# A transformer layer on eight cores: new instruction orders, a new bank plan and fewer unread matmuls

## Chip, cores and metric

The kernel runs on the eight NeuronCores of one Trainium2 chip. Each core computes one sequence of the batch and never talks to the others. The metric is device time in microseconds of the slowest core; smaller is better. Engines are named as in the profile: PE is TensorE (matmul), DVE VectorE, ACT ScalarE, POOL GpSimd, SP SyncE, which issues all DMAs.

## The reference

Input x has shape (8, 512, 128). One pre-norm layer is applied:

```
h = layernorm(x)
q, k, v = h Wq^T, h Wk^T, h Wv^T            # 16 heads of 8
x = x + softmax(causal(q k^T / sqrt(8))) v Wo^T
h = fp4(layernorm(x))
g = silu(h fp4(w_gate)^T) * (h fp4(w_up)^T)  # 352 wide
x = x + fp4(g) fp4(w_down)^T
```

`fp4` quantises blocks of 16 along the last axis: the scale is the block's largest magnitude over 6, and each value is rounded to the nearest of 0, 0.5, 1, 1.5, 2, 3, 4 and 6 times the scale.

## The kernel before

One core holds 512 tokens as four query tiles of 128 (index i, 0 to 3). Heads stand in four groups g of four heads. Each engine has its own instruction list, written out by hand in the strings of `ORDER` (line 63 on): a word is a step, its numbers are tile, pair of heads (ap), group (g0) or half (f). An engine takes its list strictly in turn; semaphores tie the lists together.

Attention. `XT0` transposes the normalised input and `XD0` drains it; `PQ` projects q and k, `HI` and `LW` split them into a high and a low fp32r part, `RP4` places them for 32-row matmuls, and `LO` copies them to SBUF (`stk`), on ACT or on DVE. `V`/`VD` make v. `S4.i.g0` computes scores of all four heads in a group or two: a mask matmul (line 712), then the products (732). `M.i.ap.g0` on DVE takes the negated row maximum (660). `SH` splits the maxima, `T` transposes them (851), `TD` drains. `E` and `E4` compute the scores again, transposed and shifted by the maxima (712, 745, 753), `X` on ACT takes the exponential into one of `PT_SLOTS` buffers (564), `PV` multiplies by v (889), `OD` drains, `OT` transposes back, `NO` on DVE divides, `ONT`/`OND` transpose again, `OA` and `OP` add x and project (912, 917).

FFN, for each tile. `AD` takes statistics (678), `CE` centres; the x_ steps quantise: absmax, scale, inverse, nudged, quotient, binade, rounder, rounded, rest, quantised; `XT`/`XTD` transpose, `G` and `U` are gate and up (930), `SI` takes Tanh (tiles 0, 1) or Silu (tiles 2, 3), `GT` and `HM` form the product, the h_ steps quantise that, `HT`/`HTD` transpose, `DA` and `DN` are the down projection on top of the residual (945, 946, 953), `YD` drains, and SP stores (`OUT`). The weights go through w_ steps of the same kind, and `WT`/`W`. Whether a step runs on DVE, POOL or ACT follows from the list it stands in. On POOL and for weights, rounding takes a separate `rounder` step.

`BANK` gives each PSUM use its bank or banks, in order of use. Before PE writes a bank it waits until the last earlier use there has been read (`claim`, line 322, with `emptied`, line 284). `B.n.w` are n unread matmuls of w columns (line 782), written to the bank of the step that follows; nothing reads them. DMAs: x in two halves and the weights at the start, one store for each tile at the end, all issued by SP.

## Time and profile before

| | us |
|---|---|
| median of 3 runs | 89.69 (89.63 to 89.85) |
| the profiled execution | 89.77 |
| its span, slowest core | 88.0 (the eight cores 85.9 to 88.0) |
| busy: PE, DVE, ACT, POOL | 75.9, 63.1, 42.3, 34.6 |

The page shows the span in 40 equal slices; a digit is the busy share of a slice in tenths, and PEclk is TensorE's granted clock in tenths of full speed:

```profile
PE   0697999589999999999989999999999978677660
PEld 0234885456766677777767866756976767446440
DVE  5754577996784997889955669587955986868900
ACT  6701348010645585641587675588959823033021
POOL 6972000030304699994102387205569873000000
PEclk9999999999999999999999999999999999999999
```

PE's digits stay at 9 from the third microsecond on to about 72 and fall in the last 16; DVE's vary; POOL has its two blocks at 28 to 42 (weights) and 58 to 72 (quantising).

### The profile page before, as it was taken

The numbers are of one execution on the slowest core, as the hardware profiler recorded it, in microseconds if no ns is written. First come the engines' busy times: TensorE is split into PE (matmuls) and PEld (weight loads), VectorE is DVE, ScalarE is ACT, GpSimd is POOL, SyncE is SP. The second block draws the span as 40 slices with busy tenths as digits, with TensorE's granted clock in tenths as the row PEclk, the third lists the DMA queues.
The fourth block names the chain that finished last, engine by engine and source line by source line (L and its number), as shares of the span: only waits on it lengthen the run. The fifth ranks groups of instructions, "written<-read, shape, count | busy, mean of one in ns | idle before, by whom it ended". The sixth has DMA issues, their size and how long they took to land.

```text
span 88.0 us, 2432 instructions; the slowest of 8 cores (85.9 to 88.0 us)
## 1 busy us (share of the span) xinstructions
PE 75.9 (86%) x944; PEld 54.6 (62%) x944; DVE 63.1 (72%) x140; ACT 42.3 (48%) x79; POOL 34.6 (39%) x86
## 2 busy tenths in 40 slices
PE   0697999589999999999989999999999978677660
PEld 0234885456766677777767866756976767446440
DVE  5754577996784997889955669587955986868900
ACT  6701348010645585641587675588959823033021
POOL 6972000030304699994102387205569873000000
PEclk9999999999999999999999999999999999999999
DMA  1584000000000000000000000000000000000000
GB/s 31 150 164 161 0 0 0 0 0 7 4 0 4 7 0 0 0 7 0 0 0 7 0 7 4 0 0 7 0 0 7 0 0 30 30 0 7 30 0 30
DMA packets 1563, 1.53 MB, mean 17 GB/s; under 512 B 144, under 2 KB 1424, under 8 KB 1552
## 3 DMA queue, kind: packets, MB, share of 16 engines
q1 hardware_dynamic: 1552, 1.38, 5.9%
q8 instruction: 8, 0.13, 0.6%
q14 instruction: 3, 0.02, 0.1%
HBM read 1.11 MB, written 0.26 MB: 16 GB/s over the span
## 4 chain that ended last, share of the span: by engine, by line
PE 63%; DVE 15%; POOL 11%; issue 4%; ACT 3%; POOLq 1%; DVEq 0%
PE ps L782 11%; PE ps L712 9%; PE ps L889 7%; PE ps L745 6%; PE ps L732 6%; PE ps L753 5%; PE ps L798 3%; PE ps L930 3%; POOL h_sum L373 2%; DVE h_binade L369 2%; PE ps L851 2%; POOL h_quotient L367 2%; PE ps L822 2%; PE ps L917 2%; DVE h_binade L371 1%
## 5 line engine op out<-in xcount | busy, mean ns | idle before, releaser
L564 ACT ACTIVATE pt<-ps 128x1024 f32<-128x1024 f32 (+2 forms) x24 | 20.8, 882 | 12.8 <-PE ps L753 12.8
L660 DVE TENSOR_REDUCE negmax<-ps 128x2 f32<-128x768 f32 (+3 forms) x24 | 24.0, 1042 | 4.0 <-PE ps L732 3.8
L782 PE MATMUL ps<-identb 128*128 128x256 bf16 (+1 forms) x75 | 13.9, 317 | 3.9 <-POOL maskt L475 3.0
L782 PEld LDWEIGHTS ps<-identb 128*128 128x128 bf16 x75 | 6.9, 103 | 8.6 <-issue 3.0
L889 PE MATMUL ps<-pt,vaug 128*32 128x128 f32 x320 | 11.0, 276 | 0.2
L889 PEld LDWEIGHTS ps<-pt,vaug 128*32 128x32 f32 x320 | 8.1, 109 | 2.2 <-issue 1.7
L348 POOL CAST shift<-negmax 128x8 fp32r<-128x8 f32 x8 | 1.5, 192 | 17.2 <-DVE negmax L660 17.2
L753 PE MATMUL ps<-stk 32*128 32x128 f32 x160 | 7.9, 257 | 0.0
L753 PEld LDWEIGHTS ps<-stk 32*128 32x128 f32 x160 | 7.7, 186 | 0.2
L745 PE MATMUL ps<-shT,sel 4*128 4x128 f32 (+3 forms) x64 | 7.6, 390 | 0.0
L712 PE MATMUL ps<-maskb,identb 128*128 128x128 bf16 (+1 forms) x48 | 5.7, 237 | 0.9 <-DVE negmax L660 0.9
L712 PE MATMUL ps<-maskt,identb 128*128 128x128 bf16 (+1 forms) x48 | 6.3, 238 | 0.0
L732 PE MATMUL ps<-stk 32*128 32x256 f32 (+3 forms) x64 | 5.7, 389 | 0.0
L524 ACT ACTIVATE shT<-ps 128x128 fp32r<-128x128 f32 x8 | 2.2, 277 | 7.2 <-PE ps L851 7.2
L745 PEld LDWEIGHTS ps<-shT,sel 4*128 4x128 f32 x64 | 3.9, 182 | 2.5 <-issue 1.7
L953 PE MATMUL ps<-wdT,hqT 128*128 128x128 f32 x24 | 3.6, 288 | 1.5 <-ACT hqT L524 1.5
L515 POOL TENSOR_SCALAR yveps<-ymv 128x1 f32<-128x1 f32 x4 | 0.8, 192 | 10.4 <-DVE ymv L680 10.4
L712 PEld LDWEIGHTS ps<-maskb,identb 128*128 128x128 bf16 x48 | 3.6, 100 | 1.8 <-DVE negmax L660 1.0
L712 PEld LDWEIGHTS ps<-maskt,identb 128*128 128x128 bf16 x48 | 3.5, 97 | 1.7 <-issue 1.0
L953 PEld LDWEIGHTS ps<-wdT,hqT 128*128 128x128 f32 x24 | 3.0, 191 | 2.2 <-ACT hqT L524 2.2
L798 PE MATMUL ps<-xnT,wa 128*128 128x256 f32 x8 | 3.9, 606 | 0.6 <-ACT xnT L524 0.6
L524 ACT ACTIVATE hqT<-ps 128x384 f32<-128x384 f32 x4 | 2.0, 491 | 4.2 <-PE ps L938 4.1
(130 smaller groups left out, 142.6 us busy)
## 6 DMA issues: line engine op xcount, KB each, us to landing
wraw<-w_ffn SPq DMA_DIRECT2D x1, 576.0 KB, 5.7
xs<-x SPq DMA_DIRECT2D x2, 128.0 KB, 2.8
wa<-w_attn SPq DMA_DIRECT2D x2, 128.0 KB, 3.5
out<-ys SPq DMA_DIRECT2D x4, 64.0 KB, 1.5
```

The lines of the kernel that those rows point to most:

```text
L524: return nc.scalar.activation(dst, src, ACT.Copy)
L564: nc.scalar.activation(pt[:, slot(i, g0), 2 * ap:2 * ap + 2, 0:w], ps[:, b0:b1 + 1:b1 - b0, 0:w], ACT.Exp, scale=SCALE).then_inc(e_done, 1)
L660: nc.vector.tensor_reduce(negmax[:, i, 2 * ap:2 * ap + 2, g0:g0 + n], ps[:, b0:b1 + 1:b1 - b0, 0:n * w].rearrange("p b (n w) -> p b n w", ...
L712: nc.tensor.matmul(ps[:, b, 0:n * w].rearrange("p (n w) -> p n w", n=n)[:, :, w - P:w], identb[:, :], mask[:, :].unsqueeze(1).to_broadcast ...
L732: mm = nc.tensor.matmul(ps[:, b, gl * w:(gl + 1) * w], stk[r:r + VW, 0, g0 + gl, i * P:(i + 1) * P], stk[r:r + VW, 1, g0 + gl, 0:w], start ...
L745: nc.tensor.matmul(ps[:, b, gl * w:(gl + 1) * w].rearrange("p (j q) -> p j q", q=P), sel[r:r + 4, (g0 + gl) % 2, :], shT[r:r + 4, i, g0 // ...
L753: mm = nc.tensor.matmul(ps[:, b, o:o + P], stk[r:r + VW, 1, g0 + gl, j * P:(j + 1) * P], stk[r:r + VW, 0, g0 + gl, i * P:(i + 1) * P], sta ...
L782: nc.tensor.matmul(dst, identb[:, :], identb[:, :].unsqueeze(1).to_broadcast([P, width // P, P]), start=first, stop=True, skip_group_check ...
L798: nc.tensor.matmul(ps[:, b, 0:HS], wa[:, side, :], xnT[:, HS * f:HS * (f + 1)], start=True, stop=True).then_inc(projected, 1)
L889: last = nc.tensor.matmul(ps[VW * a:VW * (a + 1), b, g // PAIR * P:(g // PAIR + 1) * P], vaug[:, j, G * g + a, :], pt[:, slot(i, g0), a, o ...
L930: nc.tensor.matmul(ps[:, b, 0:F], xqT[:, i, :], (wgT if name == "G" else wuT)[:, 0:F], start=True, stop=True).then_inc(chain[i], 1)
L953: last = nc.tensor.matmul(ps[:, b, 0:D], hqT[:, i, f * P:(f + 1) * P], wdT[:, f, :], start=False, stop=(f == FT - 1), skip_group_check=True)
```

## The change

The lists of PE, ACT, DVE and POOL are written anew, and so is the table of banks; the list of SP stays. On PE the unread matmuls between 14 us and the tail fall from 37 to 1, those of the tail from 29 to 8; the nine at the start stay. RP4.0 goes ahead of PQ.1.0, and V.1 comes much later. The first scores are those of tile 0, and transposed scores of tiles 2 and 3 run ahead of the PV steps of tile 2. ACT takes LO.0.3, LO.1.1 and LO.1.3 from DVE and gives it LO.1.0 and w_rounder.2. DVE takes from POOL x_quotient.0 and .2, x_quantised.1 and .2, w_quantised.1, w_rest.0, SH.3.1 and h_quantised.1, and gives it x_quantised.3 and h_quantised.2. Exponentials have eight slots instead of six. A wait on a bank of `E` can now be for a single bank: `e_done` counts two for each `X`, and a step `XS` for one bank is defined; none of the lists holds one.

```diff
 WIDE = (2, 2, 1, 1)
-PT_SLOTS = 6
+PT_SLOTS = 8
 SILU = (2, 3)
 KEPT = (3,)
 ORDER = {
     "pe":
-        "B.9.512 XT0.0 PQ.0.0 PQ.0.1 XT0.1 V.0 PQ.1.0 V.1 RP4.0 PQ.1.1 B.1.256 S4.1.0 B.3.256 S4.0.2 S4.1.2 B.6.256 "
-        "T.0.1 B.1.256 S4.0.0 B.2.256 E.0.0.2 B.1.256 E.0.1.2 RP4.1 PV.0.3 PV.0.2 T.0.0 S4.2.0 B.5.256 E.0.0.0 E.0.1.0 "
-        "S4.2.2 PV.0.0 PV.0.1 T.1.1 T.1.0 B.2.256 E.1.1.0 S4.2.3 B.5.256 E.1.1.2 S4.3.0 B.2.256 WT.2 E.1.0.0 B.3.256 "
-        "S4.2.1 B.2.256 E.1.0.2 B.1.256 S4.3.1 PV.1.0 PV.1.2 PV.1.3 T.2.0 S4.3.3 WT.0 T.2.1 PV.1.1 T.3.0 E4.2.3 OT.1 "
-        "OA.1 OT.0 B.3.256 ONT.1 E4.2.2 OP.1 ONT.0 PV.2.3 E4.2.0 OA.0 OP.0 WT.1 PV.2.2 E4.2.1 PV.2.0 S4.3.2 XT.1 "
-        "PV.2.1 G.1 E4.3.0 OT.2 OA.2 U.1 ONT.2 T.3.1 XT.0 OP.2 E4.3.3 G.0 U.0 E4.3.1 PV.3.3 PV.3.0 E4.3.2 DA.1 XT.2 "
-        "PV.3.1 G.2 U.2 PV.3.2 HT.1 DA.0 OT.3 OA.3 DN.1 ONT.3 HT.0 OP.3 DN.0 DA.2 B.13.256 XT.3 G.3 U.3 HT.2 DN.2 "
-        "B.16.256 HT.3 DN.3 ",
+        "B.9.512 XT0.0 PQ.0.0 PQ.0.1 XT0.1 V.0 RP4.0 PQ.1.1 S4.0.0 S4.0.2 S4.1.0 T.0.0 PQ.1.0 E.0.1.0 T.0.1 E.0.0.0 "
+        "RP4.1 S4.1.2 E.0.1.2 S4.3.0 E.0.0.2 T.1.0 B.1.256 T.1.1 S4.2.0 E.1.1.2 E.1.1.0 S4.2.2 E.1.0.0 E.1.0.2 S4.2.3 "
+        "PV.0.2 PV.0.3 PV.0.0 PV.1.1 S4.3.1 PV.1.0 PV.1.3 T.2.1 PV.0.1 PV.1.2 S4.2.1 E4.2.3 OT.1 OT.0 S4.3.3 T.2.0 "
+        "ONT.0 V.1 ONT.1 OA.0 OP.0 E4.2.2 T.3.0 OA.1 OP.1 E4.2.1 E4.3.1 E4.2.0 PV.2.1 WT.1 PV.2.2 S4.3.2 WT.0 PV.2.0 "
+        "XT.0 PV.2.3 E4.3.0 XT.1 OT.2 G.0 U.0 ONT.2 T.3.1 OA.2 OP.2 G.1 U.1 E4.3.3 E4.3.2 PV.3.1 PV.3.0 PV.3.3 PV.3.2 "
+        "XT.2 WT.2 OT.3 OA.3 DA.1 ONT.3 OP.3 HT.1 G.2 DA.0 DN.1 U.2 B.1.256 HT.0 XT.3 G.3 U.3 DN.0 B.4.256 HT.2 DA.2 "
+        "DN.2 B.2.256 HT.3 B.1.256 DN.3 ",
     "act":
-        "XD0.0 HI.0.0 XD0.1 HI.0.1 HI.1.0 VD.1 VD.0 LO.0.0 HI.1.1 LO.0.2 TD.0.1 X.0.0.2 X.0.1.2 LO.1.0 LO.1.2 TD.0.0 "
-        "X.0.0.0 X.0.1.0 TD.1.0 OD.0 TD.1.1 w_rounder.2 w_rounder.1 X.1.1.0 w_rounder.0 X.1.1.2 W.2 X.1.0.0 X.1.0.2 "
-        "TD.2.0 W.0 TD.2.1 OD.1 TD.3.0 X.2.0.3 X.2.1.3 OND.1 X.2.1.2 OND.0 X.2.0.2 X.2.1.0 W.1 X.2.0.0 X.2.1.1 X.2.0.1 "
-        "XTD.1 OD.2 SI.1 X.3.1.0 OND.2 TD.3.1 XTD.0 X.3.0.0 X.3.0.3 X.3.1.3 SI.0 X.3.1.1 X.3.0.1 X.3.0.2 XTD.2 X.3.1.2 "
-        "SI.2 OD.3 HTD.1 YD.1 OND.3 HTD.0 YD.0 XTD.3 SI.3 HTD.2 YD.2 HTD.3 YD.3 ",
+        "XD0.0 HI.0.0 HI.0.1 VD.0 XD0.1 LO.0.0 LO.0.2 HI.1.1 LO.0.3 TD.0.0 HI.1.0 X.0.1.0 TD.0.1 X.0.0.0 LO.1.1 LO.1.2 "
+        "LO.1.3 X.0.1.2 X.0.0.2 TD.1.1 TD.1.0 X.1.1.2 X.1.1.0 X.1.0.0 w_rounder.0 X.1.0.2 TD.2.1 OD.0 OD.1 X.2.1.3 "
+        "X.2.0.3 OND.0 TD.2.0 OND.1 VD.1 w_rounder.1 X.2.0.2 X.2.1.2 TD.3.0 X.2.0.1 X.2.1.1 X.3.0.1 X.3.1.1 X.2.0.0 "
+        "X.2.1.0 W.0 W.1 XTD.0 OD.2 X.3.1.0 SI.0 XTD.1 OND.2 X.3.0.0 TD.3.1 SI.1 X.3.0.3 X.3.1.3 X.3.1.2 X.3.0.2 OD.3 "
+        "OND.3 XTD.2 W.2 HTD.1 SI.2 YD.1 XTD.3 HTD.0 SI.3 YD.0 HTD.2 YD.2 HTD.3 YD.3 ",
     "dve":
-        "ST.0 ST.1 AG.0 ST.3 ST.2 AG.1 XN.1 XN.0 XN.3 XN.2 w_absmax LW.0.0 LW.0.1 w_scale w_inverse LW.1.0 LO.0.1 "
-        "LO.0.3 LW.1.1 M.1.0.0 M.0.1.2 M.0.0.2 M.1.1.0 M.1.1.2 M.0.0.0 M.0.1.0 M.1.0.2 LO.1.1 LO.1.3 M.2.0.0 M.2.1.0 "
-        "w_nudged M.2.1.2 w_binade.2 w_binade.1 M.2.0.2 w_binade.0 M.2.0.3 M.2.1.3 M.3.1.0 M.3.0.0 M.2.0.1 M.2.1.1 "
-        "M.3.0.1 M.3.1.1 M.3.0.3 M.3.1.3 NO.1 NO.0 AD.1 CE.1 x_absmax.1 x_scale.1 x_inverse.1 x_nudged.1 AD.0 CE.0 "
-        "x_absmax.0 x_binade.1 x_rounder.1 x_scale.0 x_inverse.0 x_nudged.0 x_binade.0 x_rounder.0 M.3.0.2 M.3.1.2 "
-        "NO.2 GT.1 HM.1 AD.2 CE.2 x_absmax.2 x_scale.2 x_inverse.2 x_nudged.2 h_absmax.1 h_scale.1 h_inverse.1 "
-        "x_binade.2 x_rounder.2 GT.0 h_nudged.1 HM.0 h_absmax.0 h_binade.1 h_rounder.1 h_scale.0 h_inverse.0 "
-        "h_nudged.0 h_binade.0 h_rounder.0 HM.2 h_absmax.2 NO.3 h_scale.2 h_inverse.2 h_quotient.2 AD.3 h_binade.2 "
-        "CE.3 x_absmax.3 x_scale.3 x_inverse.3 x_nudged.3 x_quotient.3 x_binade.3 x_rounded.3 x_rest.3 x_quantised.3 "
-        "h_rounded.2 h_rest.2 h_quantised.2 HM.3 h_absmax.3 h_scale.3 h_inverse.3 h_quotient.3 h_binade.3 h_rounded.3 "
-        "h_rest.3 h_quantised.3 ",
+        "ST.0 ST.1 AG.0 ST.3 XN.1 XN.0 ST.2 AG.1 XN.2 XN.3 LW.0.0 LW.0.1 w_absmax LO.0.1 w_scale w_inverse LW.1.1 "
+        "M.0.1.0 M.0.0.0 M.0.0.2 M.0.1.2 M.1.0.0 LW.1.0 M.1.1.0 LO.1.0 w_nudged M.1.1.2 M.1.0.2 M.3.1.0 M.3.0.0 "
+        "M.2.1.0 M.2.0.0 w_binade.2 w_binade.1 M.2.0.2 M.2.1.2 w_binade.0 w_rounder.2 M.2.1.3 M.2.0.3 M.3.1.1 M.3.0.1 "
+        "M.2.1.1 M.2.0.1 NO.0 NO.1 M.3.1.3 AD.0 CE.0 M.3.0.3 x_absmax.0 AD.1 CE.1 x_scale.0 x_absmax.1 x_inverse.0 "
+        "x_scale.1 x_inverse.1 x_nudged.0 x_nudged.1 x_quotient.0 w_quantised.1 x_binade.1 x_binade.0 w_rest.0 "
+        "x_rounder.0 x_rounder.1 M.3.1.2 x_quantised.1 M.3.0.2 SH.3.1 NO.2 GT.0 HM.0 AD.2 CE.2 x_absmax.2 GT.1 HM.1 "
+        "h_absmax.1 x_scale.2 h_scale.1 h_absmax.0 x_inverse.2 x_nudged.2 h_scale.0 h_inverse.1 x_quotient.2 "
+        "h_nudged.1 x_binade.2 h_inverse.0 x_rounder.2 h_nudged.0 h_binade.1 x_quantised.2 h_rounder.1 h_binade.0 "
+        "h_rounder.0 NO.3 h_quantised.1 AD.3 CE.3 x_absmax.3 x_scale.3 x_inverse.3 x_nudged.3 x_quotient.3 x_binade.3 "
+        "x_rounded.3 x_rest.3 HM.2 h_absmax.2 h_scale.2 h_inverse.2 h_quotient.2 h_binade.2 h_rounded.2 HM.3 h_rest.2 "
+        "h_absmax.3 h_scale.3 h_inverse.3 h_quotient.3 h_binade.3 h_rounded.3 h_rest.3 h_quantised.3 ",
     "pool":
-        "HZ ZR PL.0.0 PL.0.1 R0.0 PL.1.0 PL.1.1 R0.1 VO SH.0.1 SH.1.0 SH.0.0 SH.1.1 w_quotient.2 w_quotient.1 "
-        "w_quotient.0 w_rounded.2 w_rest.2 w_quantised.2 w_rounded.1 w_rest.1 w_quantised.1 SH.2.1 w_rounded.0 "
-        "w_rest.0 SH.2.0 w_quantised.0 SH.3.0 RS.1 x_quotient.1 RS.0 x_rounded.1 x_rest.1 x_quotient.0 x_quantised.1 "
-        "x_rounded.0 x_rest.0 x_quantised.0 SH.3.1 RS.2 x_quotient.2 x_rounded.2 x_rest.2 x_quantised.2 h_quotient.1 "
-        "h_rounded.1 h_quotient.0 h_rest.1 h_quantised.1 h_rounded.0 h_rest.0 h_quantised.0 RS.3 ",
+        "ZR R0.0 PL.0.0 R0.1 PL.0.1 PL.1.0 PL.1.1 SH.0.0 SH.0.1 SH.1.0 w_quotient.2 VO w_quotient.0 HZ SH.1.1 "
+        "w_quotient.1 w_rounded.2 w_rest.2 SH.2.1 SH.2.0 w_rounded.0 SH.3.0 RS.0 w_rounded.1 RS.1 w_rest.1 "
+        "x_quotient.1 w_quantised.2 w_quantised.0 x_rounded.0 x_rest.0 x_quantised.0 x_rounded.1 x_rest.1 RS.2 "
+        "h_quotient.1 x_rounded.2 x_rest.2 h_quotient.0 h_rounded.1 h_rest.1 h_rounded.0 RS.3 h_rest.0 h_quantised.0 "
+        "x_quantised.3 h_quantised.2 ",
     "sp": "OUT.1 OUT.0 OUT.2 OUT.3",
 }
 BANK = {
-    "XT0.0": "7", "PQ.0.0": "0", "PQ.0.1": "1", "XT0.1": "2", "V.0": "7", "PQ.1.0": "6", "V.1": "5",
...
+    "XT0.0": "7", "PQ.0.0": "0", "PQ.0.1": "1", "XT0.1": "7", "V.0": "6", "RP.0.0": "5", "RP.0.1": "4",
+    "E.0.0.0": "45", "RP.1.0": "0", "RP.1.1": "1", "RP.1.2": "2", "RP.1.3": "3", "S.1.0.2": "45", "S.1.1.2": "67",
+    "HT.0": "0", "XT.3": "6", "G.3": "6", "U.3": "4", "HT.2": "6", "DN.2": "7", "HT.3": "6",
...
 }
             return max(PVS.index((i, g)) for g in range(g0, g0 + WIDE[i])) + 1
 
 
-        def emptied(name, *at):
+        def emptied(bank, name, *at):
             if name == "XT0":
                 return xnT_ready, number("act", "XD0", *at)
             if name == "PQ":
...
             if name == "T":
                 return shift_drained, number("act", "TD", *at)
             if name == "E":
-                return e_done, number("act", "X", *at)
+                return e_done, exponentials(*at, banks("E", *at).index(bank))
             if name == "OT":
                 return chain[at[0]], done("o_normalised", *at)
             if name == "ONT":
...
             for bank in banks(name, *at):
                 before = [use for use in BANK_USES[:mine] if bank in banks(use[0], *use[1])]
                 if before:
-                    pe.wait_ge(*emptied(before[-1][0], *before[-1][1]))
+                    pe.wait_ge(*emptied(bank, before[-1][0], *before[-1][1]))
 
         def bits(ap):
             return ap.bitcast(I32)
...
             eng.tensor_copy(pairs[:, :, :, 0].bitcast(F32R), source).then_inc(shift_ready[i, gh], 1)
             engine.wait_ge(shift_ready[i, gh], 1)
             eng.tensor_tensor(pairs[:, :, :, 1], source, pairs[:, :, :, 0], ALU.subtract).then_inc(shift_ready[i, gh], 1)
+
+        def exponentials(i, ap, g0, a):
+
+            n = 0
+            for name, at in steps("act"):
+                n += {"X": PAIR, "XS": 1}.get(name, 0)
+                if (name, at) in (("X", (i, ap, g0)), ("XS", (i, ap, g0, a))):
+                    return n
 
         def placings(f, g):
 
...
                 elif name == "K":
                     i, ap, g0 = at
                     n, w = WIDE[i], P * (i + 1)
-                    pool.wait_ge(e_done, number("act", "X", i, ap, g0))
+                    pool.wait_ge(e_done, max(exponentials(i, ap, g0, a) for a in range(PAIR)))
                     diag = pt[:, slot(i, g0), 2 * ap:2 * ap + 2, 0:n * w].rearrange("p a (n w) -> p a n w", n=n)[:, :, :, w - P:w]
                     nc.gpsimd.affine_select(out=diag, in_=diag, compare_op=ALU.is_ge, fill=0.0, base=0,
                                             pattern=[[0, 2], [0, n], [1, P]], channel_multiplier=-1).then_inc(mask_done, 1)
...
                     b, = banks("T", *at)
                     act.wait_ge(shift_turned, number("pe", "T", *at))
                     drain(shT[:, i, gh, :], ps[:, b, 0:P]).then_inc(shift_drained, 1)
+                elif name == "XS":
+                    i, ap, g0, a = at
+                    w = WIDE[i] * P * (i + 1)
+                    b = banks("E", i, ap, g0)[a]
+                    act.wait_ge(e_full, number("pe", "E", i, ap, g0))
+                    k = SLOTS_IN_TURN.index((i, g0))
+                    if k >= PT_SLOTS:
+                        act.wait_ge(pv_done, last_pv(*SLOTS_IN_TURN[k - PT_SLOTS]))
+                    nc.scalar.activation(pt[:, slot(i, g0), 2 * ap + a, 0:w], ps[:, b, 0:w], ACT.Exp, scale=SCALE).then_inc(e_done, 1)
                 elif name == "X":
                     i, ap, g0 = at
                     w = WIDE[i] * P * (i + 1)
...
                     if k >= PT_SLOTS:
                         act.wait_ge(pv_done, last_pv(*SLOTS_IN_TURN[k - PT_SLOTS]))
                     nc.scalar.activation(pt[:, slot(i, g0), 2 * ap:2 * ap + 2, 0:w], ps[:, b0:b1 + 1:b1 - b0, 0:w],
-                                         ACT.Exp, scale=SCALE).then_inc(e_done, 1)
+                                         ACT.Exp, scale=SCALE).then_inc(e_done, 2)
                 elif name == "OD":
                     i, = at
                     b, = banks("O", i)
...
                         claim(pe, "O", i)
                         pe.wait_ge(v_ones, PAIR * HALVES)
                     pe.wait_ge(v_ready, PAIR * max(number("act", "VD", f) for f in range(i // HT_TILES + 1)))
-                    pe.wait_ge(e_done, max(number("act", "X", i, ap, g0) for ap in range(2)))
+                    pe.wait_ge(e_done, max(exponentials(i, ap, g0, a) for ap in range(2) for a in range(PAIR)))
                     for j in range(i + 1):
                         if j == i and on_gpsimd("K", i, 0, g0):
                             pe.wait_ge(mask_done, max(number("pool", "K", i, ap, g0) for ap in range(2)))
```

## Rows read from the trace of the kernel before

**Rows 1.** Chain of waits of the whole span (the page's part 4), shares by engine
```profile
PE 63%; DVE 15%; POOL 11%; issue 4%; ACT 3%; POOLq 1%; DVEq 0%
```

**Rows 2.** Busy time by stretch: start:end, length, then each engine's busy us (instructions), clock, DMA
```profile
15.41:58.81 43.40, 41.48 (x591) 29.74 (x592) 33.97 (x56) 21.99 (x43) 18.80 (x40) 1.00 0.01 2
58.81:73.13 14.32, 13.66 (x236) 10.65 (x234) 10.88 (x31) 10.36 (x16) 9.27 (x14) 1.00 0.02 7
73.13:86.03 12.90, 8.99 (x62) 6.89 (x62) 8.75 (x25) 2.82 (x8) 0.75 (x2) 1.00 0.04 11
...
76.00:80.00 4.00, 2.30 (x11) 1.22 (x8) 3.03 (x8) 1.11 (x3) 0.00 (x0) 1.00 0.02 4
```

**Rows 3.** Timeline of VectorE, the first reductions: start us, us, engine, line, operation, tiles
```profile
15.41 4.87 DVE L660 TENSOR_REDUCE negmax<-ps 128x4 f32<-128x1024 f32 x5 [0.21 <-PE ps L732]
```

**Rows 4.** Chain that ended last, in order of time: start us, us, engine, tile, line
```profile
58.81 0.31 DVE ystats L678
...
73.13 0.31 DVE ystats L678
...
77.84 1.44 PE ps L930 x4
...
79.30 0.54 DVE hh L696
...
83.00 0.54 DVE hq L381
...
84.77 0.95 PE ps L953 x6
```

**Rows 5.** Timeline of ScalarE and VectorE before the first reductions
```profile
9.25 0.38 ACT L524 ACTIVATE qk<-ps 128x256 fp32r<-128x256 f32 x1 [1.37 <-PE ps L798]
...
11.22 0.42 DVE L651 TENSOR_TENSOR qk<-ps,qk 128x256 fp32r<-128x256 f32 x1 [1.13 <-ACT qk L524]
...
11.79 0.60 DVE L406 RECIPROCAL w_inverse<-w_scale 128x72 f32<-128x72 f32 x1
```

**Rows 6.** Timeline of TensorE: early matmuls, and unread ones in the tail
```profile
3.01 4.02 PE L782 MATMUL ps<-identb 128*128 128x512 bf16 x9 [3.01 <-POOL maskt L475]
...
8.02 2.05 PE L798 MATMUL ps<-xnT,wa 128*128 128x256 f32 x4 [0.56 <-ACT xnT L524]
...
13.46 0.70 PE L798 MATMUL ps<-xnT,wa 128*128 128x256 f32 x2
...
74.67 1.58 PE L782 MATMUL ps<-identb 128*128 128x256 bf16 x13
```

**Rows 7.** Groups by line and form on VectorE: busy us, mean ns | idle before, releaser
```profile
L654 DVE CAST stk<-ps 128x512 fp32r<-128x512 f32 x4 | 2.6, 686 | 0.9 <-PE ps L809 0.9
...
L402 DVE TENSOR_REDUCE w_absmax<-wraw 128x72 f32<-128x1152 f32 x1 | 1.4, 1353 | 0.8 <-DMA wraw<-w_ffn 0.8
...
L381 DVE TENSOR_TENSOR hq<-h_quotient,h_scale 128x352 f32<-128x352 f32 x2 | 1.0, 524 | 0.1
...
L367 DVE TENSOR_TENSOR x_quotient<-yc,x_inverse 128x128 f32<-128x128 f32 x1 | 0.3, 291 | 0.0
```

**Rows 8.** Timeline of VectorE and GpSimd where they meet, and VectorE alone
```profile
64.73 0.34 DVE L369 TENSOR_SCALAR h_binade<-h_quotient 128x352 int32<-128x352 int32 x1 [0.80 <-POOL h_quotient L367]
...
67.33 0.93 POOL L377 TENSOR_TENSOR h_quotient<-h_binade,h_sum 128x352 f32<-128x352 f32 x1
67.40 1.05 DVE L369 TENSOR_SCALAR h_binade<-h_quotient 128x352 int32<-128x352 int32 x1 [0.90 <-POOL h_quotient L367]
...
71.42 0.79 POOL L381 TENSOR_TENSOR hq<-h_quotient,h_scale 128x352 f32<-128x352 f32 x1
...
71.73 0.85 DVE L440 SCALAR_TENSOR_TENSOR h_quotient<-hh,h_inverse 128x352 f32<-128x352 f32 x1
...
80.95 0.53 DVE L440 SCALAR_TENSOR_TENSOR h_quotient<-hh,h_inverse 128x352 f32<-128x352 f32 x1
```

**Rows 9.** Timeline of ScalarE, the load of the Silu table
```profile
67.53 1.28 ACT L591 ACT_TABLE_LOAD   x1
```

28 rows, old and new, of the table BANK are left out of this document.

## The prediction, made before the changed kernel ran

> **What bounds the kernel now.** The chain of waits comes first [rows 1]: PE holds 63% of it, DVE 15%, POOL 11%. PE is on the path for most of the span, but a busy PE is not a bound by itself, so the next view is the busy time by stretch [rows 2]. I cut the span at three DVE instructions that every order must reach: the first reduction of scores (15.41), the statistics of query tile 2 (step AD.2, 58.81) and those of tile 3 (AD.3, 73.13), then the drain of the last output tile (YD.3, which ends at 86.03) [rows 2 to 4]. In the first stretch, 43.40 us, PE is busy 41.48 and DVE 33.97: PE sets the pace and DVE idles 9.43. Between the two marks PE's order holds 37 unread matmuls. In the second, 14.32 us, PE still shows 13.66, but its last 10 us of work only follow DVE and POOL, which quantise tiles 0 to 2 in turns. In the third, 12.90 us, one serial chain of tile 3 is left: AD.3, its quantising, gate and up, quantising again, down, drain.
>
> So a gain has to come from DVE's idle 9.43 us, which PE's unread work and its order cause, and can be lost where DVE and POOL share the tail.
>
> **Term 1, before the first reduction: -1.0.** Before, the second half's transposed input is drained ahead of HI.0.1, so the low half LW.0.1 on DVE starts at 11.22 [rows 5]. After, ScalarE drains HI.0.1 right behind the second matmul PQ.0.1, which ends at 8.02 + 2.05 = 10.07 [rows 6]; with ScalarE's drain of about 0.4 LW.0.1 ends near 10.94. RP4.0 now stands before PQ.1.0 and V.1 on PE and can run at 11.1. DVE is then the queue that counts: w_absmax 1.35 (moved behind LW.0.1), LO.0.1 0.69, the small w_scale (about 0.2), w_inverse 0.60, LW.1.1 0.42 [rows 5, 7] make 3.3 with their gaps. The first M starts at about 14.4 instead of 15.41. XN.0 comes 0.4 earlier and XN.2, XN.3 later by 0.6; both are hidden, since PE is in its nine unread matmuls until 7.03 [rows 6] and in PQ until 10.07. POOL puts R0.0 ahead of the PL steps; their readers come after 11.
>
> **Term 2, first reduction to AD.2: -1.5.** DVE's work first. It keeps its 24 reductions and gains x_quotient.0 and x_quantised.1 (0.29 each), w_quantised.1 and w_rest.0 (0.524 for 352 columns, so 0.57 each for 384) [rows 7], LW.1.0 0.42 [rows 5], w_rounder.2 and SH.3.1 (0.35 to 0.4 each; a rounder of 352 columns took 0.34 when free [rows 8]); it loses one copy LO (0.69) net of those that fall outside. That is +2.2: 36.2 us.
>
> Then its waits. The 37 unread matmuls (13 in a row took 1.58, 0.12 each [rows 6]) leave, some 4.5 us. Not all of it is gain: I walk the new lists and find PE waiting about 4 us in this stretch, mostly a bank that a reduction or an exponential still reads, or SH.x, 0.1 to 0.6 at a time. What DVE itself then waits for: scores in five places (S4.1.2 behind X.0.0.0, S4.2.3, S4.3.1, S4.2.1 and E4.2.2's neighbours), 1.2 together; x_rest.1 on POOL 0.5; GT.0 on the Tanh 0.65; gaps between dependent steps about 1.1; and waiting on POOL's running instruction, 1.9 (next paragraph). Together 5.4: 36.2 + 5.4 = 41.6, a little more for hops, 41.9 against 43.40. From below: without the waits on POOL 39.9 to 41.0 (-2.4). From above: if all 9.43 of idle time stay, 45.6 (+2.2). I take the walk, since each wait in it is shorter than those it replaces.
>
> The price of two engines in SBUF at once: a binade (fp32, SBUF to SBUF) takes 0.34 when POOL is idle and 1.05 when POOL's 0.93 instruction started 0.07 before it; it ends 0.2 after POOL's [rows 8]. A step of DVE with two SBUF inputs, h_quotient.2, took 0.85 against 0.53 while POOL ran [rows 8]. So each such DVE step waits for the end of POOL's running instruction. In term 2 that hits w_quantised.1 behind w_quantised.2 (0.85) and the two x_rounder steps behind w_quantised.0 and x_rounded.0 (0.55 and 0.5).
>
> The Trainium skill, "SBUF — State Buffer", section "SBUF: two separate sides", says that VectorE and GpSimd share a pair of ports as an exclusive lock, held for a whole instruction, and that a VectorE step with two SBUF inputs wants it too. By that rule the quotients, rests and products moved to DVE pay on both engines, since POOL is held up as well; at half of the 3 us that these steps last by [rows 7], an estimate, that would be some 1.5 us more than my sum, near 88. No row before shows POOL held up.
>
> Term 2 at no cost: the count of e_done goes by banks now (two per X), but no XS step is in the list, so ScalarE's instructions are the same ones; eight slots of exponentials only allow four E4 steps ahead of PV.2.1, and no X waited on PV before. ScalarE has two more LO and one w_rounder less; its idle time covers them. Output DMAs keep their order (tiles 1, 0, 2, 3).
>
> **Term 3, AD.2 to AD.3: -2.1.** Before 14.32 with DVE busy 10.88 [rows 2]. HM.2, its absmax, scale, inverse and quotient (2.35) move behind AD.3, so DVE's work here falls to 9.0, with x_quotient.2, x_quantised.2 and h_quantised.1 in it. POOL is busy nearly all the time from h_quotient.1 on, and its instructions last 0.8 to 0.95: x_rounder.2, h_nudged.0, h_binade.1, h_binade.0, h_rounder.0 and h_quantised.1 wait on them, 3.5 together in my walk. 12.2. Bounds: 10.8 if none waits (-3.5), 13.4 if every one meets a full POOL instruction (-0.9). I take the walk, nearer to the contended rows. PE is not late: PV.3.2 ends near 64 and AD.3 comes at 68.
>
> **Term 4, AD.3 to the end of YD.3: +1.4.** Same chain, three additions. From AD.3 to HM.3: 6.17 before (73.13 to 79.30 [rows 4]). After, POOL is still in h_rest.0 and h_quantised.0 when x_quotient.3 and x_binade.3 come (+0.5), XT.3 needs HM.2 (its bank was U.2's), and DVE runs HM.2 to h_rounded.2 ahead of HM.3, seven steps, 3.05 where 2.65 passed waiting (+0.4). HM.3 to the end of h_quantised.3: 4.24 before (79.30 to 83.54), plus h_rest.2 in between, 0.5. Then 2.5 to the end of YD.3 at 86.03, unchanged. x_quantised.3 and h_quantised.2 move to POOL (0.40 and 0.79 there by my reading of the same steps, 0.29 and 0.52 on DVE [rows 7]); the second is off the path. The Silu table, 1.28 [rows 9], is loaded before SI.2 while DVE still has 1 us to go to HM.2; without that cover it costs the difference, under 0.5. From below +0.7 (no waits on POOL).
>
> **Sum.** -1.0 - 1.5 - 2.1 + 1.4 = -3.2. The profiled execution took 89.77 with a span of 88.0; 86.6 by the sum. The median shown is 89.69, 0.08 less, so 86.5. Likeliest case's own range 85.2 to 87.8 (half a microsecond of error in each term, and the upper bound of term 3).
>
> **Rivals.**
> 1. POOL and DVE meet less often than I count: -1.0 - 2.4 - 3.5 + 0.7 = -6.2, 83.5. For it: several collisions in the walk are decided by less than 0.1 us. Against: POOL's busy stretch in term 3 is dense.
> 2. The matmul clock falls in the tail. PE has long waits there now: about 2 us ahead of ONT.3, then waits around XT.3 and HT.2; before, 13 and 16 unread matmuls filled such places and the emptiest 4 us (76 to 80) still had PE busy 2.30 at full clock [rows 2, 6]. If G.3, U.3, HT.3 and DN.3 run at 1.2 instead of 2.4 GHz: G and U took 1.44 for four, DN.3 0.95 [rows 4]; their streaming part doubles, +1.0 net of DVE's slack, +0.6 for DN, +0.4 for XT and HT: 88.5. The Trainium skill, "TensorE: Matmul & The Clock Gate", section "HAM oscillation — how this bites in real kernels", says that waits between bursts of matmuls can put the clock back to half; no row here shows a wait long enough to test it.
> 3. Slower: the clock rises late at the start. Before, PE had worked almost without a break since 3.01 when the same fp32 product fell from 0.51 per instruction (2.05 for four at 8.02) to 0.35 (0.70 for two at 13.46) [rows 6]; the page's clock row reads full there too, so only durations show the lower of the two levels, 1.2 and 2.4 GHz. Now PE waits in several places from 12 to 16 us, where unread matmuls stood. Each microsecond of PE work left at half rate costs one, less the waits it fills (about 1.8): if it lasts until 19.5 the gain of 3.2 is gone, and until 20, 90.2.
> 4. The waits only change owner: DVE keeps its idle 9.43 in term 2 and gets 2.2 us more work, so term 2 is +2.2 and the sum +0.5: 90.2. It decides when the idle time there exceeds 8.9 us (5.7 and the 3.2 of the sum). For it: 4 us of PE waits in my walk, each of which could be longer; against: fewer PE instructions stand before each reduction.
>
> **Numbers.** Chances: my sum 0.50, rival 1 0.12, rival 2 0.17, rival 3 0.08, rival 4 0.13. Predicted 86.5. The range 83.5 to 89.9 leaves out part of rival 1 below (0.04) and most of rivals 3 and 4 above (0.15). A measurement tells this kernel from no change at about 0.3%, so faster means under 89.4: 0.50 + 0.12 + 0.16 = 0.78, less 0.03 for terms that miss together, 0.75. Within 0.3%: 0.06. Slower: 0.19.
>
> **What would show it.** Right: first M near 14.4, AD.2 near 55 to 57, AD.3 near 67 to 69, YD.3 ending 14 us later; DVE's idle time in term 2 near 5.5; DVE steps of 0.34 stretched to 0.8 or more beside POOL. Wrong: reductions waiting 1 us and more on scores (rival 4); S4 groups in 13 to 20 us twice as long as later ones (rival 3); G.3 and DN.3 longer than 1.44 and 0.95 (rival 2); AD.3 before 66 (rival 1). The prediction as a whole is wrong if AD.2 is not earlier than 58.

## The result, and the profile after it

The changed kernel takes 94.13 us (median of 4, 94.00 to 94.23); the kernel before, on the same chip, 89.72 (89.63 to 89.85). The ratio is 1.0498, with a 95% interval of 1.0473 to 1.0524: **4.4 us slower**, where 86.5 had been forecast. Where a later kernel's runs are spread over several microseconds, single cores lose their clock in some executions; a ratio is given only where the undisturbed executions allow one.

The page of the profiled execution (span 92.4, core 5) shows the cause in one row. These are the row of the granted clock in 40 slices and, from part 4, the chain's shares, which answer to [rows 1].

```profile
PEclk9999999999965555599999957999999999958996
...
PE 57%; DVE 22%; POOL 8%; issue 6%; ACT 3%; POOLq 0%; ACTq 0%
```

A 9 is full clock, and all digits before were 9. Now there are three falls: 26 to 39 us, 53 to 57 and 80 to 84. The chain's shares alone would have misled: PE's went down from 63%. The busy time by stretch, cut at the same DVE steps as [rows 2], says what the falls cost (start:end, length, busy us of PE, PEld, DVE, ACT and POOL, clock, DMA).

```profile
14.32:63.83 49.51, 46.84 (x581) 32.75 (x582) 35.10 (x64) 24.15 (x47) 16.45 (x39) 0.83 0.01 2
63.83:74.64 10.81, 9.46 (x195) 7.56 (x193) 9.30 (x30) 5.92 (x11) 6.07 (x9) 1.00 0.01 3
74.64:90.38 15.74, 11.63 (x61) 8.33 (x61) 11.19 (x29) 5.34 (x12) 3.62 (x6) 0.89 0.04 13
24.00:28.00 4.00, 3.63 (x32) 2.42 (x31) 3.61 (x4) 0.94 (x3) 1.19 (x3) 0.74 0.01 2
28.00:36.00 8.00, 8.00 (x60) 5.79 (x58) 3.34 (x7) 3.64 (x5) 1.72 (x2) 0.50 0.01 2
36.00:40.00 4.00, 4.00 (x55) 2.62 (x53) 1.82 (x2) 0.87 (x1) 0.66 (x3) 0.56 0.01 2
40.00:44.00 4.00, 3.91 (x89) 2.78 (x85) 3.37 (x4) 1.05 (x3) 0.00 (x0) 1.00 0.02 4
```

The first three lines are the terms; the others cut the first fall out. From the first reduction to AD.2: 49.51 against 43.40, though PE runs ten instructions fewer there. From 28 to 36 PE is never idle and DVE has 3.34 us of work in 8. A clock of 0.50 is the lower level, 1.2 GHz. TensorE's timeline at the fall (start, us, what, idle before and what ended it):

```profile
22.98 0.27 PE L728 MATMUL ps<-maskb,identb 128*128 128x128 bf16 x2 [0.31 <-DVE negmax L676]
...
24.22 0.39 PE L769 MATMUL ps<-stk 32*128 32x128 f32 x4
...
25.45 0.47 PE L728 MATMUL ps<-maskb,identb 128*128 128x128 bf16 x4 [0.37 <-ACT pt L580]
25.86 0.69 PE L748 MATMUL ps<-stk 32*128 32x384 f32 x4
...
29.62 0.94 PE L769 MATMUL ps<-stk 32*128 32x128 f32 x8
...
36.84 2.36 PE L905 MATMUL ps<-pt,vaug 128*32 128x128 f32 x40
...
40.08 1.08 PE L905 MATMUL ps<-pt,vaug 128*32 128x128 f32 x32
```

Ahead of the fall PE waits 0.31 and 0.37 at a time, as the walk foresaw. Then eight of E's products (L769) take 0.94, where the same eight take 0.56 at full clock in a later kernel of this study; PV's take 0.059 each at the lower level and 0.034 when the clock is back. DVE feels it as waits for scores, 11.0 us in 8 waits, where it was 3.8 in 7 (from the first reduction to AD.3):

```profile
DVE negmax L676 <- PE ps L748: 11.0, 8, 2.9
```

The tail has the other loss: G.3 and U.3 take 2.63 where [rows 4] had 1.44, and HM.3 waits for them; DN.3 is at 0.95 again. Chain in order of time, answering to [rows 4]:

```profile
80.43 2.63 PE ps L946 x4
...
83.09 0.52 DVE hh L712
...
87.36 0.54 DVE hq L388
...
89.12 0.95 PE ps L969 x6
```

### The profile page after: what moved, and what is told of

Same layout as the page of the kernel before. It is cut to its first block, busy times and chain, and to the rows that moved or that the text cites. A ratio compares the mean times of both kernels' runs of the same rounds, so it can differ in the third digit from the quotient of the medians.

```text
span 92.4 us, 2319 instructions; the slowest of 8 cores (88.0 to 92.4 us)
## 1 busy us (share of the span) xinstructions
PE 78.4 (85%) x887; PEld 54.7 (59%) x887; DVE 64.0 (69%) x146; ACT 42.3 (46%) x80; POOL 31.5 (34%) x79
## 4 chain that ended last, share of the span: by engine, by line
PE 57%; DVE 22%; POOL 8%; issue 6%; ACT 3%; POOLq 0%; ACTq 0%
PE ps L728 10%; PE ps L905 9%; DVE negmax L676 6%; PE ps L748 6%; PE ps L761 6%; PE ps L769 5%; PE ps L798 4%; PE ps L946 4%; PE ps L814 3%; PE ps L825 2%; POOL h_quotient L384 2%; DVE hq L388 2%; ACT pt L580 2%; PE ps L979 1%; PE ps L838 1%
## 5 line engine op out<-in xcount | busy, mean ns | idle before, releaser
L676 DVE TENSOR_REDUCE negmax<-ps 128x2 f32<-128x1024 f32 (+3 forms) x24 | 24.1, 1042 | 11.0 <-PE ps L748 11.0
L905 PE MATMUL ps<-pt,vaug 128*32 128x128 f32 x320 | 12.7, 313 | 0.0
L905 PEld LDWEIGHTS ps<-pt,vaug 128*32 128x32 f32 x320 | 9.7, 125 | 1.9 <-issue 1.1
L769 PEld LDWEIGHTS ps<-stk 32*128 32x128 f32 x160 | 9.5, 214 | 0.1
L769 PE MATMUL ps<-stk 32*128 32x128 f32 x160 | 9.4, 283 | 0.0
L798 PE MATMUL ps<-identb 128*128 128x512 bf16 (+1 forms) x18 | 5.8, 452 | 3.0 <-POOL maskt L482 3.0
L748 PE MATMUL ps<-stk 32*128 32x128 f32 (+3 forms) x64 | 6.5, 435 | 0.0
L380 POOL TENSOR_TENSOR w_sum<-w_binade,w_quotient 128x384 f32<-128x384 f32 x3 | 3.0, 997 | 8.9 <-DVE w_binade L378 8.9
L798 PEld LDWEIGHTS ps<-identb 128*128 128x128 bf16 x18 | 2.1, 124 | 5.1 <-POOL maskt L482 3.0
L748 PEld LDWEIGHTS ps<-stk 32*128 32x128 f32 x64 | 3.0, 201 | 1.9 <-issue 1.4
L946 PE MATMUL ps<-wgT,xqT 128*128 128x352 f32 x8 | 3.7, 552 | 0.4 <-ACT xqT L531 0.4
```

The source lines that it names most:

```text
L380: return eng.tensor_tensor(t, c, v, ALU.add)
L676: nc.vector.tensor_reduce(negmax[:, i, 2 * ap:2 * ap + 2, g0:g0 + n], ps[:, b0:b1 + 1:b1 - b0, 0:n * w].rearrange("p b (n w) -> p b n w", ...
L748: mm = nc.tensor.matmul(ps[:, b, gl * w:(gl + 1) * w], stk[r:r + VW, 0, g0 + gl, i * P:(i + 1) * P], stk[r:r + VW, 1, g0 + gl, 0:w], start ...
L769: mm = nc.tensor.matmul(ps[:, b, o:o + P], stk[r:r + VW, 1, g0 + gl, j * P:(j + 1) * P], stk[r:r + VW, 0, g0 + gl, i * P:(i + 1) * P], sta ...
L798: nc.tensor.matmul(dst, identb[:, :], identb[:, :].unsqueeze(1).to_broadcast([P, width // P, P]), start=first, stop=True, skip_group_check ...
L905: last = nc.tensor.matmul(ps[VW * a:VW * (a + 1), b, g // PAIR * P:(g // PAIR + 1) * P], vaug[:, j, G * g + a, :], pt[:, slot(i, g0), a, o ...
```

## The experiments

Two theories stood at the start. **A**: nothing is wrong with the new order; the unread matmuls that left were what held TensorE's clock. **B**: the order itself makes the reductions wait, and the clock follows from that. All edits below are in PE's list unless another is named; `B.n.256` are n unread matmuls of 128 rows and 256 columns, and `F` are the same ones into the bank of the step that follows.

**The kernel before, its own order, without the 37 unread matmuls of the middle (e2).**

```
- ... PQ.1.1 B.1.256 S4.1.0 B.3.256 S4.0.2 S4.1.2 B.6.256 T.0.1 ...
+ ... PQ.1.1 S4.1.0 S4.0.2 S4.1.2 T.0.1 ...
```

> The kernel before without its 37 unread matmuls between 14 and 46 us; order and banks as before. Theory A: the clock falls to half somewhere between 16 and 45 us and the time rises to 91 to 96. Theory B (the new order is at fault): the clock stays, and the time is 87.5 to 90, since up to 4 us of PE work leave a stretch where PE sets the pace.

It took 97.44, the kernel before 88.33 on that chip (one execution of each). Busy time by stretch, slowest core:

```profile
16.00:20.00 4.00, 3.43 (x31) 1.96 (x31) 3.40 (x5) 0.28 (x1) 0.80 (x4) 0.76 0.00 0
20.00:24.00 4.00, 4.00 (x50) 3.05 (x48) 2.46 (x4) 2.08 (x4) 0.79 (x4) 0.50 0.03 6
...
44.00:48.00 4.00, 4.00 (x59) 2.82 (x58) 2.36 (x2) 1.02 (x1) 1.32 (x4) 0.50 0.01 4
48.00:52.00 4.00, 4.00 (x54) 2.80 (x54) 2.36 (x2) 1.70 (x6) 0.21 (x1) 0.90 0.00 0
```

The old order falls too, from about 18 to 49, more than twice as long as the new one. B's forecast fails; A's way is right, though 97.44 lies above its 91 to 96.

**The kernel before without the 29 of its tail (e4)** (`B.13.256` and `B.16.256` out).

> The kernel before without the 29 unread matmuls of its tail (13 behind DA.2, 16 ahead of HT.3). Theory A: the clock falls in the tail, G.3, U.3, HT.3 and DN.3 get longer, time 90.7 to 92. Rival (the tail's waits are too short to matter): clock full to the end, time 89.5 to 89.9.

92.02 against 88.33, one execution of each. On the slowest core the clock falls at 77 and stays at 0.50 to the end, in the place that the second rival had named. PE was mostly idle just before (busy 1.30 us of the four from 74 to 78), so this run does not separate waits from what PE runs. Nor is all of the 3.7 us the clock's. Two of its cores began late, and before's execution on that chip has none that long (spans 85.6 to 86.5): from the first reduction to the end of YD.3 its cores take 72.2 to 73.1, those of the kernel before 70.6, so the tail's unread matmuls are worth 1.6 to 2.5.

What makes a core late can be read from the kernel before. On cores 0 and 7 the first projection products take 2.05 for four [rows 6]; on the other six cores the same four take 1.10, here on core 1:

```profile
8.02 1.10 PE L798 MATMUL ps<-xnT,wa 128*128 128x256 f32 x4 [0.56 <-ACT xnT L524]
```

So TensorE is still at its lower level there on the late cores, as the third rival read it, and their first reduction comes at 15.23 and 15.41 instead of 13.38 to 13.72. It is so in the changed kernel (five cores with 2.05, first reduction at 14.17 to 14.32; three with 1.10, at 12.37 to 12.98), and late cores of the runs below show the same. Times of single executions hold this difference of 1 to 2 us too, which is why lengths from the first reduction on are given beside them below.

**The changed kernel with unread matmuls in five places between 13 and 25.5, 19 where it had one (f1).**

```
- PQ.1.1 S4.0.0 S4.0.2 S4.1.0 ... RP4.1 S4.1.2 E.0.1.2 S4.3.0 E.0.0.2 T.1.0 B.1.256 T.1.1
+ PQ.1.1 F.3.0 S4.0.0 S4.0.2 F.4.1 S4.1.0 ... B.4.256 RP4.1 S4.1.2 E.0.1.2 B.3.256 S4.3.0 E.0.0.2 T.1.0 B.5.256 T.1.1
```

> The changed kernel with 19 more unread matmuls (256 columns, 128 rows, as the others) where PE waited between 13 and 25.5 us: 3 ahead of S4.0.0, 4 ahead of S4.1.0, 4 ahead of RP4.1, 3 ahead of S4.3.0, 4 more ahead of T.1.1, each in a bank that is free by then. Theory A (the clock fell because these waits stood empty): no half clock from 26 to 39 us, AD.2 at 57 to 59 instead of 63.8, time 4 to 6.5 us less than the changed kernel's 94.1 if the falls at 53 and 80 stay. Theory B (what the new order puts side by side lets it fall, filled or not): the fall at 26 stays, time within 1 us of 94.1.

88.84 against 89.51, one execution of each. That is not yet faster than the kernel before: here no core began late (first reductions at 12.28 to 13.00), and from the first reduction to the end of YD.3 its cores take 71.7 to 72.2, those of the kernel before 70.6 and of the changed kernel 73.1 to 76.1. On the slowest core the fall only moved, to 28 to 38, and those at 53 and 80 were gone; other cores still fall near 30, 47 and 75. So A's forecast of no half clock from 26 to 39 missed.

**Only five more, at the last of these places (f3)** (`B.1.256` before T.1.1 becomes `B.6.256`).

> The changed kernel with five more unread matmuls at one place only, ahead of T.1.1, that is in the last wait before the fall (0.6 us). If that wait alone tips the clock: no fall at 26, time as in the run with all five places filled. If the waits from 13 us on count together: the fall comes as before or up to 4 us later, time 92.5 to 94.5.

91.1, between its two forecasts. The cores differ (spans 85.5 to 89.2, mean clock 0.960 to 0.898): one has no fall before 45, two still fall at 23.

**The same 19, in the same places, on 32 rows of the array instead of 128 (f5).** This asks whether PE's standing still is what lowers the clock.

```
- nc.tensor.matmul(dst, identb[:, :], identb[:, :].unsqueeze(1).to_broadcast([P, width // P, P]),
+ k = P if width > 2 * P else VW
+ nc.tensor.matmul(dst, identb[0:k, :], identb[0:k, :].unsqueeze(1).to_broadcast([k, width // P, P]),
```

VW is 32; the first nine, of 512 columns, stay as they are, those of the tail change too, and the `F` ones use rows 64 to 95.

> As the run with all five places filled, but every unread matmul after the nine at the start uses 32 rows of the array instead of 128: the same number, length and places. If it is PE standing still that lets the clock fall: as that run, to 0.5 us. If it is how much of the array the matmuls before it used: the fall at 26 stays, time 93 to 95.

94.22, as if nothing had been added. Busy time by stretch, slowest core:

```profile
20.00:24.00 4.00, 4.00 (x53) 2.53 (x51) 2.98 (x4) 2.56 (x5) 2.18 (x8) 1.00 0.01 4
24.00:28.00 4.00, 4.00 (x33) 2.46 (x33) 3.44 (x5) 1.04 (x3) 1.20 (x3) 0.75 0.00 0
28.00:32.00 4.00, 4.00 (x32) 2.85 (x30) 1.35 (x3) 1.99 (x2) 0.00 (x0) 0.50 0.02 6
```

PE has no gap at all from 20 to 28, and the clock falls at 26 as without them. This core began late and none did with 128 rows, so the two times overstate the difference. On cores that began early, the way from the first reduction to AD.2 is 46.6 to 49.4 with 32 rows, 46.6 to 49.1 in the changed kernel and 45.1 to 46.7 with 128 rows; three of six fall at 23 with 32 rows, none of eight before 27 with 128. So, by one execution of each, it isn't the waits that decide here; it is what PE runs. The scores, the products ahead of the exponentials and the spreads (L748, L769, L825) work on 32 rows; the masks, the unread ones and PV on 128, and in the changed kernel the clock came back at 39.5, right behind PV's 40 products (an order in time; no run tests that step).

**More of them: 33 up to 33 us (f2); then also 9 in the middle and 36 in the tail (f6).** New places are E.1.1.2, E.1.1.0, S4.2.2, E.1.0.0, E.1.0.2, S4.2.3; then T.3.0, WT.1, WT.0, XT.1; then OA.3, DA.1, HT.0, XT.3, HT.2, HT.3.

> The changed kernel with the 19 unread matmuls of 128 rows of f1_fill_to_26 and 14 more before E.1.1.2, E.1.1.0, S4.2.2, E.1.0.0, E.1.0.2 and S4.2.3. Theory A, the clock alone makes the changed kernel slow: in f1 the clock was 0.50 from about 28 to 37.8, so those 10 us held work of 5 us at full clock; DVE has part of it covered, as the fall moved from 26 to 28 with 19 more. If the fall goes altogether, the first reduction stays near 13.0 to 14.4, AD.2 comes at 55.5 to 57 (41.9 later by the forecast's walk, a little more for the fillers), AD.3 10.8 after it, and the kernel takes 85.0 to 86.5. Rival B, the fillers stand on the path and only swap one loss for another, or the fall moves on to 33 and later: AD.2 at 58.5 or later and 88 to 89.5.

> f2 with ten more places filled: before T.3.0, WT.1, WT.0 and XT.1 in the middle (9 unread matmuls), and 36 more in the tail, before OA.3, DA.1, HT.0, XT.3, HT.2 and HT.3. Theory A: if f2 still has a fall at 53 or 80 it goes here, and the time is 85 to 86.5; if f2 has none, f6 is within 0.4 of f2, since PE waits in all of these places. Rival B, the fillers stand on the path: f6 is slower than f2 by 0.5 or more, since 45 matmuls of 0.11 are 5 us of PE work.

Ratios to the kernel before 0.987 (0.9844 to 0.9895) and 0.9882 (0.9853 to 0.9912): 88.64 and 88.60, no 85 to 86.5. In the second the clock is full on six cores and 0.98 on two, and still it is two microseconds over the forecast; so the clock was not all. PE is now busy 29.09 of the 29.30 us from 10.7 to 40: the unread matmuls had themselves become the bound. In the tail, those before OA.3 and DA.1 held AD.3 up (11.75 after AD.2, 10.81 without).

**The middle filled, the tail as changed (g1); and with 19 instead of 33 up to 33 us (g2).**

```
- F.3.0 F.4.1 B.4 B.3 B.5 B.3 B.2 B.2 B.3 B.2 B.2
+ F.2.0 F.2.1 B.2 B.2 B.3 B.2 B.1 B.1 B.2 B.1 B.1
```

> f2 with the nine unread matmuls before T.3.0, WT.1, WT.0 and XT.1, and the changed kernel's own tail. In f2 some cores still had a fall between 46 and 54; the 36 unread ones that f6 added in the tail delayed AD.3 by 0.9 (11.75 after AD.2 against 10.81). Theory A: no fall in the middle on any core, AD.2 at 58 to 58.4, AD.3 10.8 later, and 87.4 to 88.2. Rival: without the tail's unread matmuls the clock falls again at 80 as in the changed kernel, and the time is 88.5 to 89.5.

> g1 with 19 in place of its 34 unread matmuls between 12 and 33. In f6 PE has no gap left from 10.7 to 40, so theory P says that the unread matmuls themselves have become the bound of this stretch: 15 fewer at about 0.11 are 1.6 us, and if the clock holds, AD.0 comes 0.8 to 1.6 earlier than in g1 and the kernel takes 86.0 to 87.3. Rival C, the clock needs them: it falls again between 24 and 40, AD.0 comes later than in g1, and the time is 88.5 to 92. Third way, DVE has the pace there and PE only waits again: AD.0 within 0.3 and the same time as g1.

Ratios 0.9924 (0.9871 to 0.9977) and 0.9718 (0.9677 to 0.976). The first, 88.73, has the rival's time but not its cause: no core falls at 80, and three of eight still fall at 47 (mean clock 0.975), in spite of the nine. At full clock the stretch from the first reduction to AD.0 is 28.75 with 33 and 27.86 with 19: 0.89 for 14, 0.06 each, half of their own time. Theory P holds; the other half stood in waits.

**x_quantised.2 and h_quantised.1 back on POOL**, once over the fully filled kernel (f7) and once over the one with the middle filled (g3).

```
-dve  ... h_binade.1 x_quantised.2 h_rounder.1 ... NO.3 h_quantised.1 AD.3 ...
+dve  ... h_binade.1 h_rounder.1 ... NO.3 AD.3 ...
+pool ... x_rest.2 x_quantised.2 h_quotient.0 h_rounded.1 h_rest.1 h_quantised.1 h_rounded.0 ...
```

> f6 with x_quantised.2 and h_quantised.1 given back to POOL. In the changed kernel they take 0.86 and 1.23 on VectorE beside a running POOL, against 0.29 and 0.52 alone. Theory L, VectorE waits there for POOL's running instruction: VectorE loses 2.1 us of work between AD.2 and AD.3, POOL gains 1.2 (0.40 and 0.79), so AD.3 comes 0.8 to 1.5 earlier after AD.2 than in f6, and the end 0.3 to 1.0 earlier. Rival, POOL is itself the late engine there: AD.3 is no more than 0.4 earlier, h_rest.0 and h_quantised.0 run on into tile 3's chain, and the end is 0 to 0.8 later.

> g1 with x_quantised.2 and h_quantised.1 back on POOL: f7 without the tail's unread matmuls, which hid the answer there (AD.3 waited 1.42 for PE). Theory L, VectorE's two steps of 0.86 and 1.23 are mostly waits for POOL's running instruction: VectorE reaches AD.3 0.8 to 1.5 earlier after AD.2 than in g1, and the end is 0 to 1.0 earlier. Rival, POOL or PE is late there anyway: AD.3 moves by less than 0.4, and the end is the same or up to 0.8 later, since POOL has 1.2 us more to do before tile 3's chain.

Ratios 0.9897 (0.9862 to 0.9933) and 0.9961 (0.994 to 0.9982): the same as f6's and no gain on g1's. Theory L falls. From AD.2 to AD.3 it is 11.58 (58.74 to 70.32), 0.76 longer than with the two steps on VectorE. VectorE's timeline:

```profile
66.43 1.05 DVE L379 TENSOR_SCALAR h_binade<-h_quotient 128x352 int32<-128x352 int32 x1 [1.59 <-POOL h_quotient L377]
67.52 0.97 DVE L381 TENSOR_SCALAR h_binade<-h_binade 128x352 f32<-128x352 f32 x1
```

POOL's 0.40 for x_quantised.2 stands ahead of h_quotient.0, DVE waits 1.59 for that, and then both of its h_binade steps meet a running POOL. AD.3 waits 1.34 for PE behind NO.3, and that is where h_quantised.1 had stood, so taking it away gave nothing. The two stretched steps on DVE were the lesser evil.

**Thinner, in three steps:** 21 more in the tail where PE waits anyway (before HT.0, XT.3, HT.2, HT.3) over the 19 and 9 (h1); from there 11 for the 19 (h2), and, apart from that, 5 for the 9 (h3).

> g2 with 21 more unread matmuls in the tail where PE waits for a whole chain anyway (before HT.0, XT.3, HT.2 and HT.3), and none before OA.3 and DA.1, which delayed AD.3 in f6. In g2 the cores that began late and kept the clock would give 86.9, and one core still lost 1.5 us to a fall near 80. Theory A: that fall goes, the spread between runs shrinks, 86.7 to 87.2. Rival: the unread matmuls of the tail stand ahead of waiting transposes and cost as much as the fall, 87.5 or more.

> h1 with 11 in place of 19 unread matmuls between 12 and 33. Theory P, they are the bound there: 8 fewer at 0.11 give up to 0.9, so first M to AD.2 is 42.4 to 42.9 against 43.3 in g2, and 85.8 to 86.5 if the clock holds. Rival C, the clock falls again between 24 and 40, as with 6 in f3: first M to AD.2 is 45 or more, and 88 to 91.

> h1 with 5 in place of 9 unread matmuls before T.3.0, WT.1, WT.0 and XT.1. Theory P: 4 fewer give up to 0.4 between AD.0 and AD.2 (15.46 in g2), 86.3 to 87.0. Rival C: the clock falls near 48 to 56 as in f2, AD.0 to AD.2 is 16 or more on some cores, and 87.5 to 89.

The first gives 87.08 (ratio 0.9679, 0.9643 to 0.9714), the third **86.64** (0.9637, 0.9596 to 0.9679): faster than both kernels. The second gives 88.36 to 91.82 in six executions. The second's clock rows on cores 5 and 2 of one execution:

```profile
PEclk9999999999999999999999999999999999999998
...
PEclk9999999999995555799999858999999999999998
```

One program, one execution: six cores keep the clock (spans 83.1 to 84.9), two lose it at 27 (88.8 and 88.9), and the kernel's time is that of the slowest core. With 11 both outcomes occur; with 19 none of the 24 cores looked at fell there. With 5 in the middle one core does fall at 47 (core 2, mean clock 0.977): AD.0 to AD.2 is 16.69 on it, as rival C said, and though it began early it was the slowest, 84.7 against 84.5. So 86.64 stands at the edge.

**The control: the kernel before with 23 in place of its 37 (h4).**

```
- B.1 S4.1.0 B.3 S4.0.2 S4.1.2 B.6 T.0.1 ... S4.2.0 B.5 E.0.0.0 ... S4.2.3 B.5 E.1.1.2 ...
+ B.1 S4.1.0 B.2 S4.0.2 S4.1.2 B.3 T.0.1 ... S4.2.0 B.3 E.0.0.0 ... S4.2.3 B.3 E.1.1.2 ...
```

> The kernel before with 23 in place of its 37 unread matmuls in the middle. Theory O, the new order itself is worth the gain of g2, and before's own unread matmuls mostly stand in waits: 89.0 to 90.5 with the clock held, or up to 94 where it falls. Rival U, the gain of g2 over before is only that fewer unread matmuls stand on PE's path: 14 fewer at 0.12 give up to 1.7 here too, 88.0 to 88.8.

Ten executions took 89.46 to 101.33. In seven a core loses its clock, at the worst down to a mean of 0.83; the other three give no difference that counts (0.9966, 0.9927 to 1.0005). By that time rival U falls; by the cores' own lengths it does not. From the first reduction to the end of YD.3 the seven cores that kept their clock in the profiled execution take 69.4 to 69.5, those of the kernel before 70.6. In the three executions the slowest spans are 87.0 to 87.1, where before's are 87.6 to 88.4, but the times lie 2.5 to 2.7 over the span and not 1.8 to 1.9 as in before's; what fills that difference is not shown. The two orders, each on a core that began late and kept its clock from the first reduction on; first the new one (19, 5 and the tail), then the old one with 23:

```profile
14.08:57.06 42.98, 41.53 (x602) 29.65 (x603) 35.00 (x63) 24.19 (x47) 16.61 (x39) 1.00 0.01 2
57.06:67.88 10.82, 9.46 (x195) 7.56 (x193) 9.31 (x30) 5.93 (x11) 6.06 (x9) 1.00 0.01 3
67.88:82.54 14.66, 12.10 (x82) 9.26 (x82) 11.08 (x29) 5.35 (x12) 3.61 (x6) 1.00 0.05 15
```

```profile
15.34:57.62 42.28, 40.24 (x578) 28.42 (x577) 34.05 (x57) 22.08 (x43) 18.76 (x40) 1.00 0.01 3
57.62:71.91 14.29, 13.63 (x236) 10.62 (x233) 10.86 (x30) 10.32 (x16) 9.24 (x14) 1.00 0.02 7
71.91:84.79 12.88, 8.98 (x62) 6.88 (x62) 8.75 (x25) 2.83 (x8) 0.75 (x2) 1.00 0.03 10
```

The new order is ahead by 2.25 at YD.3's end (82.54 against 84.79), by the start (1.26) and the stretch from AD.2 to AD.3 (3.47); in the middle it is 0.70 and in the tail 1.78 behind. The old order's 42.28 for 43.40 is rival U's point: of the 2.2 us by which the new order is shorter than before from the first reduction on (68.46 for 70.62), 1.2 came in the old order too, with fewer unread matmuls alone. That needs a clock that holds, and with 23 the old order held it on all cores in three executions of ten only.

## Why the prediction was wrong

The table has the terms in us: forecast, the changed kernel, and the same order with its clock held (h3: 19, 5 and the tail).

| term | before | forecast | changed | clock held |
|---|---|---|---|---|
| 1, to the first reduction | 15.41 | 14.4 | 14.32 | 14.08 |
| 2, to AD.2 | 43.40 | 41.9 | 49.51 | 42.98 |
| 3, to AD.3 | 14.32 | 12.2 | 10.81 | 10.82 |
| 4, to the end of YD.3 | 12.90 | 14.3 | 15.74 | 14.66 |
| sum | 86.03 | 82.8 | 90.38 | 82.54 |

**The step that failed is in term 2**: "The 37 unread matmuls ... leave, some 4.5 us. Not all of it is gain." They were priced as PE time and as waits; that they held the clock was asked of the start only (third rival) and of the tail only (second). Of the 7.6 us by which term 2 was missed, 6.5 came back with the clock, the cost of the unread matmuls that hold it already taken off: 49.51 against 42.98. The old list should have raised the question: up to S4.3.1 it puts unread matmuls behind every second or third step, between products on 32 rows. A profile whose clock row reads full everywhere does not say what keeps it full; the run of the kernel before without them does (97.44).

Rival 4's sign, reductions that wait 1 us and more on scores, showed as well: DVE's idle time in term 2 is 14.4, over the 8.9 at which that rival was to decide. But its cause, the order, is not what the runs show: with the clock held the longest such wait is 1.1 (1.2 before) and all of them are 4.1 in place of 11.0.

The prediction also looked for long waits: its second rival cites the Trainium skill, "TensorE: Matmul & The Clock Gate", section "HAM oscillation — how this bites in real kernels", for waits between bursts of matmuls that put the clock back. Between the first reduction and the fall, PE's waits were 0.31 to 0.42. The kernel before had one of 0.92 (16.65 to 17.57 us, where its row of PE reads 5 and not 9) and kept its clock. The Trainium skill, "TensorE: Matmul & The Clock Gate", section "A second HAM failure mode: psum-queue depth-cycling", says that frequent short idles between groups of matmuls make the clock swing too. The trace agrees in part, since the waits were for banks and short; but the run with 32-row matmuls in those waits had PE busy 4.00 of 4.00 and fell at the same time, so here short idles were not what decided.

**Term 1 held**: 14.32 for 14.4, LW.0.1 first and w_absmax behind it, as worked out. Rival 3's sign did not show: the products of S4.1.0 at 16 us take 0.51, as those of S4.1.2 at 21 do.

**Term 2 but for the clock**: 42.98 with 22 unread matmuls in the stretch, at 0.06 to 0.08 each (0.89 for 14, and 0.31 for 4 in the middle, where AD.0 to AD.2 went from 15.44 to 15.13). Without them it would be some 41.5, an estimate; 41.9 was forecast. No run can show it, since without them the clock falls. DVE's work was 35.0 for 36.2, its idle time 8.0 with them for 5.5. So at full clock the fourth rival, waits that only change owner (idle over 8.9), does not come true either, though the idle time stands nearer to its 8.9 than to 5.5. By the estimate above the unread matmuls own 1.4 of the 2.5 between; the rest is not assigned.

**Term 3 was over-priced**, 10.8 for 12.2, at the lower bound of 10.8, but not because none waits. Of the six steps that were to wait for POOL three did: x_rounder.2 took 0.65 (0.23 in the kernel before), h_rounder.0 0.95 for 0.33, h_quantised.1 1.23 for 0.52; h_nudged.0, h_binade.1 and h_binade.0 were not stretched, and x_quantised.2, which was not named, took 0.86 for 0.29 [rows 7]. VectorE and GpSimd in the changed kernel:

```profile
70.29 0.86 DVE L388 TENSOR_TENSOR xq<-x_quotient,x_scale 128x128 f32<-128x128 f32 x1 [0.88 <-POOL x_quotient L384]
...
72.52 0.93 POOL L384 TENSOR_TENSOR h_quotient<-h_binade,h_sum 128x352 f32<-128x352 f32 x1
73.41 0.93 POOL L380 TENSOR_TENSOR h_sum<-h_binade,h_quotient 128x352 f32<-128x352 f32 x1
73.48 1.23 DVE L388 TENSOR_TENSOR hq<-h_quotient,h_scale 128x352 f32<-128x352 f32 x1 [0.34 <-POOL h_quotient L384]
```

The sum does not come out of its own numbers either: 9.0 of work and 3.5 of waits make 12.5, not 12.2. And the 9.0 comes from before's busy 10.88, which already holds before's own collisions (the two h_binade steps at 1.05 and 0.83 and an h_nudged at 0.61, together some 1.6 over their free durations), so part of the cost was counted twice. Busy came out at 9.30, with the new stretches in it; only 1.51 was idle. The dearest stretch, h_quantised.1, cost next to nothing: it stood between NO.3 and AD.3, where AD.3 waits for PE anyway (1.34 in the run that has this step on POOL). "PE is not late" had left that wait out.

The 1.5 us that the prediction set beside its sum after the Trainium skill, "SBUF — State Buffer", section "SBUF: two separate sides", for POOL held up by VectorE's two-input steps, was too much, but the hold itself shows. With the clock held, x_quotient.1 on POOL takes 0.84 beside w_quantised.1 on VectorE; it takes 0.40 in the kernel before:

```profile
47.11 0.84 POOL L377 TENSOR_TENSOR x_quotient<-yc,x_inverse 128x128 f32<-128x128 f32 x1 [0.61 <-DVE x_inverse L438]
47.14 0.55 DVE L391 TENSOR_TENSOR wraw<-w_quotient,w_scale 128x384 f32<-128x384 f32 x1
```

On the changed kernel's slowest core VectorE's step is the longer one (0.79), and POOL's next, w_quantised.2, takes 1.16 where it took 0.84. Beside x_quantised.2 and h_quantised.1 POOL's steps were not lengthened (0.79 and 0.93). So POOL lost 0.3 to 0.4 us in this place, and the trace agrees with the rule in its kind: one engine's step waits for the other's.

**Term 4**: 14.66 for 14.3 with the clock held (HM.2 to h_rounded.2 before HM.3, as told). In the changed kernel 1.1 more, the second rival's price of 1.0 for G.3 and U.3 at half rate: there as described, but its bill stopped at 88.5 because it stood in the tail alone.

By its own test (wrong if AD.2 is not earlier than 58) the prediction failed at 63.83. That the clock-held order ends at 82.54 where 82.8 was summed owes something to errors that cancel: term 2 short by 1.1, term 3 long by 1.4.

## What to carry to other kernels

Before you take out matmuls that nobody reads, take them out alone, in the old order: what they hold is not in a profile in which it is held. Count what an engine runs, not only how busy it is; in this kernel full gaps with the wrong matmuls were worth nothing. Put them back where PE waits anyway, thin them with an eye on every core, and stop before the cores begin to differ, since the slowest one sets the time. Compare cores that began alike. And when a stretch's busy time is taken over into a sum, take out the stretched instructions before adding new ones.

## What the runs showed of the hardware

- On cores that began early, 19 unread matmuls on 128 rows of the array brought the way from the first reduction to AD.2 from 46.6 to 49.1 us down to 45.1 to 46.7; the same number on 32 rows left it at 46.6 to 49.4, at PE busy 4.00 of 4.00 ahead of the fall on the slowest core.
- The same program loses the clock on some of its cores and not on others in one execution (h2: mean clock 0.919 and 0.918 against 0.994 to 1.000), and differs from one execution to the next (h4: 89.46 to 101.33).
- The cores fall into two groups by when TensorE's clock rises: the first four projection products take 2.05 or 1.10 us, and the first reduction comes at 14.08 or at 12.6 to 13.5 in the best kernel, at 15.23 and 15.41 or at 13.4 to 13.7 in the kernel before. Where the clock then holds, the later group sets the time.
- POOL and VectorE hold each other up in both directions: h_quantised.1 on VectorE took 1.23 for 0.52, x_quotient.1 on POOL 0.84 for 0.40.
